# Rotary halves, stacked operands and row maxima moved by DMA, and a new order of the pair loop

## The chip, the cores and the metric

One core of one Trainium2 chip runs the whole kernel. The metric is the device time of one execution in microseconds; three executions before the change gave 3346.75, 3350.7 and 3351.81 us, median 3350.7. The profiled execution took 3334.88 us.

## The reference

The input `x` is 16 sequences of 512 tokens of 256 numbers. It is normalised per token, and two branches are computed from the normalised `xn` and added to `x`.

```python
c_q, c_kv = h @ w_down_q.T, h @ w_down_kv.T           # h = layer norm of xn with scale and bias; width 128
q, k, v   = up-projections to 16 heads of 64
q, k      = rope(q), rope(k)                          # pairs (2i, 2i+1) of each head are turned
out       = softmax(q k^T / 8) v @ w_out.T + xn       # 512 x 512 scores per head
```

The second branch assigns the 8192 tokens evenly to 8 experts (for each expert in turn the 1024 best of the tokens that are left), and adds to each token a two-layer gelu network of its expert. The turning of a pair, which the change is about, is `even*cos - odd*sin` and `even*sin + odd*cos`.

## The kernel before

Three stages follow each other: layer norm and routing scores (`layer_norm_stage`, to about 142 us), attention (`attention_stage`, to about 2899 us) and the experts (`ffn_stage`). The change is in the attention stage, and in how its weights are loaded and split in the first one.

**Tiling.** Attention walks over 16 sequences (`b`), and in each over 8 pairs of heads (`p`); `g = 8*b + p` counts pairs. A pair has its 128 rows of q and of k on the 128 partitions, 64 for each head, and the 512 tokens along the free dimension. Every engine has its own instruction list in a written-out order, and the engines meet only through semaphores. `x_order` lists the uses of the one PSUM bank `xb` (projections, routing totals and denominators), `ring` are two double banks for scores, `mb` a double bank for the maxima, `po` the one for the output of a pair.

**What one turn of the pair loop does.** It scores pair g, takes the row maxima of pair g+1 and projects pair g+2:

- *Projection.* For q and for k PE multiplies twice: with the weights (`qA`, `kA`) and with the weights whose even and odd columns are swapped (`qB`, `kB`). Each is three matmuls (`mm3`, L436 to L438), since the float32 operands are split into a rounded part and a rest. `rotate` (L878, DVE) multiplies the first with cos and the second with the signed sin, and GpSimd adds them (`sum_q` L998, `sum_k` L1005) into `qr` and `kr`.
- *Splitting.* ACT rounds `qr` and `kr` (`rounded`, L661, L662, L665; `rounded_k`, L670). The q part of a head is written twice, to its own 64 partitions of `qC` and to the other 64; the k part is written to `kA` and to `kB`. DVE and GpSimd subtract the rounded parts for the rests (`k_rest` L861, `q_rest` L866 and L991), so that two matmuls give the scores of a head.
- *Maxima.* PE forms the scores once for each query (`maxima`, L496, four steps of two matmuls), DVE reduces each step to its negated maximum (`reduce`, L870), PE transposes the eight columns (L501), and DVE spreads them into eight rows of `qD` (`row_maxima`, L884), which the scores matmul (L513, L514) adds.
- *Attention.* ACT takes exponentials (L678) of scores from PE; GpSimd adds the probability tiles two by two (`add_half`, L1012); PE multiplies with V (L524) and, with ones, sums the halves for the denominators (L534); DVE transposes these (`den_rows` L893), inverts them (`reciprocals` L897, L899) and scales the output (`normalise` L906).
- *Routing.* `route_first` and `route_second` run one step of a threshold search per pair on DVE (L741 to L821), during the first 14 sequences: the 16 pairs of two sequences hold one search, with its steps in the first twelve or thirteen of them. The counts are summed over the partitions by PE (L544, `total`) and copied by `take_total` (L732).

The first two pairs are projected in a prologue. In pair 4 PE also transposes the next sequence (L450), and in pair 5 it computes its latents (`latents`), with ACT's copies and GpSimd's rests (L986) between the two and behind the second. At a sequence's end PE does the output projection of all eight pairs (L557, 64 instructions), DVE adds it (L954), and PE makes V (`values`).

**Orders and queues.** In the pair loop PE goes: scores 0, scores 1, maxima 0, qA, maxima 1, scores 2, qB, maxima 2, scores 3, kA, total, maxima 3, kB, transpose of the maxima, three of four `times_v`, denominators, the last `times_v`. ACT rounds pair g+1 ahead of the four exponentials of pair g. The SP queue issues only a few transfers per sequence, all between DRAM and `zr`.

## Time and profile before

| what | value |
|---|---|
| median of three executions | 3350.7 us |
| profiled execution, and its span | 3334.88 us, 3333.1 us |
| PE busy | 2860.1 us (86%) |
| PE weight loads | 1791.9 us (54%) |
| DVE busy | 2280.7 us (68%) |
| ACT busy | 1463.4 us (44%) |
| GpSimd (POOL) busy | 1447.2 us (43%) |
| mean granted PE clock | 0.962 |

The span reaches from the first to the last instruction. Weight loads run beside matmuls. "L878" is line 878 of the kernel; at_rot, at_mixed and so on are the program's tiles (`xb` is at_mixed, `mb` at_maxima, `po` at_out). A bracket at the end of a timeline row gives how long the engine had been idle before, and what ended it.

### The profile page before, as it was taken

The numbers are of one execution on the slowest core, as the hardware profiler recorded it, in microseconds if no ns is written. First come the engines' busy times: TensorE is split into PE (matmuls) and PEld (weight loads), VectorE is DVE, ScalarE is ACT, GpSimd is POOL, SyncE is SP. The second block draws the span as 40 slices with busy tenths as digits, with TensorE's granted clock in tenths as the row PEclk, the third lists the DMA queues.
The fourth block names the chain that finished last, engine by engine and source line by source line (L and its number), as shares of the span: only waits on it lengthen the run. The fifth ranks groups of instructions, "written<-read, shape, count | busy, mean of one in ns | idle before, by whom it ended". The sixth has DMA issues, their size and how long they took to land. (4 is left out here: it accounts for less than half of the span.)

```text
span 3333.1 us, 40785 instructions
## 1 busy us (share of the span) xinstructions
PE 2860.1 (86%) x12466; PEld 1791.9 (54%) x12466; DVE 2280.7 (68%) x3558; ACT 1463.4 (44%) x1959; POOL 1447.2 (43%) x913
## 2 busy tenths in 40 slices
PE   3578888888888898889888989898889899789998
PEld 1244545454545454545454545454545555478887
DVE  4458685868685858586868586867677666456665
ACT  3445353535444545454544444535354545233332
POOL 2135353435353534343534343444444566544432
PEclk8779999999999999999999999999999999889999
DMA  6300000000000000000000000000000000043331
GB/s 233 139 0 7 13 7 14 7 13 7 14 7 13 7 14 7 13 7 14 7 13 1 21 1 13 7 10 11 7 13 7 13 7 13 16 132 100 126 114 39
DMA packets 77828, 100.81 MB, mean 30 GB/s; under 512 B 16688, under 2 KB 60592, under 8 KB 77360
## 3 DMA queue, kind: packets, MB, share of 16 engines
q1 hardware_dynamic: 67248, 72.97, 6.7%
q0 software_dynamic: 10368, 25.21, 2.4%
q8 instruction: 109, 1.79, 0.2%
q14 instruction: 103, 0.84, 0.1%
HBM read 64.57 MB, written 33.59 MB: 29 GB/s over the span
## 5 line engine op out<-in xcount | busy, mean ns | idle before, releaser
L1012 POOL TENSOR_TENSOR at_halves<-at_probs 128x1024 f32<-128x1024 f32 x256 | 608.1, 2376 | 531.6 <-ACT at_probs L678 438.4
L678 ACT ACTIVATE at_probs<-at_ring 128x1024 f32<-128x1024 f32 x512 | 511.7, 1022 | 628.9 <-PE at_ring L514 628.9
L870 DVE TENSOR_REDUCE at_mx<-at_maxima 128x2 f32<-128x1024 f32 x512 | 618.5, 1208 | 96.8 <-PE at_maxima L496 96.4
L496 PE MATMUL at_maxima<-at_kA,at_qC 128*128 128x512 f32 x1024 | 374.1, 448 | 149.9 <-DVE at_mx L870 121.7
L524 PE MATMUL at_out<-at_probs,at_V 128*64 128x512 f32 x2048 | 490.9, 600 | 0.0
L513 PE MATMUL at_ring<-at_qC,at_kA 128*128 128x512 f32 x1024 | 431.2, 421 | 1.1 <-issue 0.5
L514 PE MATMUL at_ring<-at_qD,at_kB 72*128 72x512 f32 x1024 | 415.3, 406 | 0.0
L991 POOL TENSOR_TENSOR at_qD<-at_qr,at_qC 64x512 fp32r<-64x512 f32 x128 | 184.4, 1440 | 462.4 <-ACT at_kA L665 462.1
L861 DVE TENSOR_TENSOR at_kA<-at_kr,at_kA 64x512 fp32r<-64x512 f32 x256 | 192.9, 754 | 245.7 <-ACT at_kA L665 227.5
L496 PEld LDWEIGHTS at_maxima<-at_kA,at_qC 128*128 128x128 f32 x1024 | 170.7, 197 | 289.2 <-DVE at_mx L870 160.1
L998 POOL TENSOR_TENSOR at_qr<-at_rot 128x512 f32<-128x512 f32 x128 | 164.2, 1283 | 285.1 <-DVE at_rot L878 285.1
L513 PEld LDWEIGHTS at_ring<-at_qC,at_kA 128*128 128x128 f32 x1024 | 200.6, 196 | 145.7 <-issue 97.0
L665 ACT CAST at_kA<-at_kr 64x512 fp32r<-64x512 f32 x256 | 157.9, 617 | 264.7 <-POOL at_kr L1005 262.7
L524 PEld LDWEIGHTS at_out<-at_probs,at_V 128*64 128x64 f32 x2048 | 136.0, 137 | 237.8 <-issue 220.4
L534 PE MATMUL at_mixed<-at_halves,ones 128*64 128x512 f32 x1024 | 241.6, 592 | 0.0
L688 ACT COPY at_V<-at_ring 128x1024 f32<-128x1024 f32 x64 | 64.9, 1014 | 389.5 <-PE at_ring L438 389.5
L557 PE MATMUL at_maxima<-at_wo,at_oT 128*128 128x256 f32 x1024 | 225.3, 381 | 0.0
L514 PEld LDWEIGHTS at_ring<-at_qD,at_kB 72*128 72x128 f32 x1024 | 201.0, 196 | 41.1
L878 DVE TENSOR_TENSOR at_rot<-at_mixed,at_cos 128x512 f32<-128x512 f32 x256 | 176.9, 691 | 58.4 <-PE at_mixed L438 52.7
L557 PEld LDWEIGHTS at_maxima<-at_wo,at_oT 128*128 128x128 f32 x1024 | 193.2, 190 | 38.6 <-issue 13.0
L1234 PE MATMUL ff_ps_o<-ff_w,ff_hh 128*128 128x256 f32 x1536 | 201.6, 283 | 9.1 <-DVE ff_hh L1325 9.1
L1234 PEld LDWEIGHTS ff_ps_o<-ff_w,ff_hh 128*128 128x128 f32 x1536 | 197.5, 188 | 19.8 <-DVE ff_hh L1325 11.4
(165 smaller groups left out, 4739.0 us busy)
## 6 DMA issues: line engine op xcount, KB each, us to landing
rows_scratch<-ln_zb SPq DMA_DIRECT2D x16, 1024.0 KB, 8.6
at_zr<-rows_scratch SPq DMA_DIRECT2D x32, 512.0 KB, 3.4
ff_raw<-in_w SPq DMA_DIRECT2D x16, 1024.0 KB, 8.2
ln_x<-in_x SPq DMA_DIRECT2D x16, 512.0 KB, 3.4
rows_scratch<-at_zr SPq DMA_DIRECT2D x16, 512.0 KB, 3.0
raw_wq<-in_wq SPq DMA_DIRECT2D x1, 1024.0 KB
raw_wk<-in_wk SPq DMA_DIRECT2D x1, 1024.0 KB
at_wo<-in_woT SPq DMA_DIRECT2D x1, 1024.0 KB
```

The lines of the kernel that those rows point to most:

```text
L496: last = T.matmul(mb[:, i], qC[:, par, head, q * P:(q + 1) * P], kA[:, par, head], start=True, stop=True)
L513: T.matmul(slot[:, head], kA[:, par, head, keys], qC[:, par, head], start=True, stop=False)
L514: last = T.matmul(slot[:, head], kB[0:DH + MROWS, par, head, keys], qD[0:DH + MROWS, par, head], start=False, stop=True)
L524: last = T.matmul(po[head * DH:(head + 1) * DH], V[:, kt, h * DH:(h + 1) * DH], probs[:, p % 2, kt, head], start=(kt == 0), stop=(kt == TQ ...
L534: last = T.matmul(xb[head * DH:(head + 1) * DH], t["ones"][:, 0:DH], halves[:, half, head], start=(half == 0), stop=(half == 1))
L557: last = T.matmul(mb[:, q // 2, (q % 2) * D:(q % 2 + 1) * D], oT[:, p, q * P:(q + 1) * P], wo[:, p], start=(p == 0 and q % 2 == 0), stop=( ...
L678: A.activation(probs[:, p % 2, kt], ring[ring_local(b, "S", p, kt) % 2][:], ACT.Exp, scale=SCALE).then_inc(ring_read, 1)
L861: V_.tensor_tensor(kA[o, par, head], kr[s], kA[s, par, head].bitcast(F32), ALU.subtract).then_inc(alo_ready, 1)
L870: V_.tensor_reduce(mx[:, 2 * j:2 * j + 2], mb[:], AX.X, ALU.max, negate=True).then_inc(m_read, 1)
L991: G.tensor_tensor(qD[0:DH, p % 2, 0], qr[0:DH], qC[0:DH, p % 2, 0].bitcast(F32), ALU.subtract).then_inc(qlo_ready, 1)
L1012: G.tensor_tensor(halves[:, half], probs[:, p % 2, 2 * half], probs[:, p % 2, 2 * half + 1], ALU.add).then_inc(halves_added, 1)
L1234: last = T.matmul(acc(q), xx, ww, start=(f == 0 and m == 0 and q % 2 == 0), stop=(f == NF - 1 and m == 2), skip_group_check=True)
```

## The change

Each head pair is projected once, and what the second projection, the second copies and the eight rows of maxima did is done by transfers from SBUF to SBUF on the SP queue.

- **Rotary.** `rotate` becomes one DVE operation with 1024 results: the projection times cos and times sin (`turns`). `cross` moves the sin half with even and odd partitions exchanged into `crossed` (two DMAs of 64 partitions by 2 KB), and `sum_k`, `sum_q` add it.
- **Stacking.** The copies of L662 and L670 become two DMAs of the same size per head (`stack`).
- **Maxima.** ACT copies the eight transposed rows (`maxima_copied`), and one DMA lays them into a single row of `qD` (`spread_maxima`); the second matmul of the scores contracts 65 rows in place of 72.
- **Order.** PE: maxima 0, k, scores 0, maxima 1, scores 1, q, scores 2, maxima 2, scores 3, (z, latents), total, maxima 3, three `times_v`, transpose of maxima, last `times_v`, denominators. ACT rounds pair g+2 behind the exponentials of pair g. The rests on DVE move with it.
- **Weights.** `wq` and `wk` lose their swapped halves.
- GpSimd adds the probability tiles in twos after the change as before it (L1012).

The diff, cut to the transfers, the waits of the scores, and the orders of PE, ACT, DVE and GpSimd:

```diff
+            def cross(n, what, g):
+                w, done, summed = (0, q_crossed, qr_ready) if what == "q" else (1, k_crossed, kr_ready)
+                sp.wait_ge(x_read, n + 1)
+                sp.sem_inc(reload, 1)
+                if not (isinstance(g, int) and g == 0):
+                    sp.wait_ge(summed, g)
+                    sp.sem_inc(reload, 1)
+                sp.dma_start(crossed[0::2, w], rot[1::2, w, 1]).then_inc(done, 16)
+                sp.dma_start(crossed[1::2, w], rot[0::2, w, 1]).then_inc(done, 16)
+            def stack(g, p, head):
+                par, s = p % 2, slice(head * DH, (head + 1) * DH)
+                o = slice((1 - head) * DH, (2 - head) * DH)
+                if not (isinstance(g, int) and g == 0):
+                    sp.wait_ge(q_stacked[head], 16 * g)
+                    sp.sem_inc(reload, 1)
+                    sp.wait_ge(k_stacked[head], 16 * g)
+                    sp.sem_inc(reload, 1)
+                sp.wait_ge(hi_ready, 2 * g + head + 1)
+                sp.sem_inc(reload, 1)
+                sp.dma_start(qC[o, par, head].bitcast(F32), qC[s, par, head].bitcast(F32)).then_inc(q_stacked[head], 16)
+                sp.dma_start(kB[0:DH, par, head].bitcast(F32), kA[s, par, head].bitcast(F32)).then_inc(k_stacked[head], 16)
+            def spread_maxima(g, p):
+                sp.wait_ge(m_copied, g + 1)
+                sp.sem_inc(reload, 1)
+                sp.dma_start(qD[DH:DH + 1, p % 2].rearrange("o h (t n) -> o (h t) n", t=TQ).bitcast(F32),
+                             mrows[:].bitcast(F32)).then_inc(m_rows, 16)
...
+                for p in range(PAIRS):
+                    g = PAIRS * b + p
+                    if not last or p + 1 < PAIRS:
+                        stack(g + 1, p + 1, 0)
+                    spread_maxima(g, p)
+                    if not last or p + 1 < PAIRS:
+                        stack(g + 1, p + 1, 1)
+                    if not last or p + 2 < PAIRS:
+                        for what in ("k", "q"):
+                            cross(x_at(xs, (what, p + 2)), what, g + 2)
...
                 slot = ring_slot(n, ring_local(b, "S", p, kt))
                 if kt == 0:
-                    pe.wait_ge(m_rows, g + 1)
+                    pe.wait_ge(m_rows, 16 * (g + 1))
                     pe.wait_ge(qlo_ready, 2 * g + 2)
-                    pe.wait_ge(kb_ready, g + 1)
+                    for head in range(2):
+                        pe.wait_ge(k_stacked[head], 16 * (g + 1))
                 keys = slice(kt * P, (kt + 1) * P)
...
+                    mxs(0)
+                    proj("k")
                     scores(b, g, p, 0)
+                    mxs(1)
                     scores(b, g, p, 1)
-                    mxs(0)
-                    proj("qA")
-                    mxs(1)
+                    proj("q")
                     scores(b, g, p, 2)
-                    proj("qB")
                     mxs(2)
                     scores(b, g, p, 3)
-                    proj("kA")
-                    if ("total", p) in X[xs[1]]:
-                        total(xs, i, p)
-                    mxs(3)
-                    proj("kB")
-                    if nxt:
-                        maxima_rows(g + 1)
                     if p == 4 and not last:
                         transpose_z(b + 1, ring_at(b, "z"))
                     if p == 5 and not last:
                         latents(b + 1, ring_at(b, "c"))
+                    if ("total", p) in X[xs[1]]:
+                        total(xs, i, p)
+                    mxs(3)
+                    for kt in range(TQ - 1):
+                        times_v(b, g, p, kt)
+                    if nxt:
+                        maxima_rows(g + 1)
                     for j in range(2):
                         if LIST_AT.get((xs[1], j)) == p:
                             earlier(xs, i, j)
-                    for kt in range(TQ - 1):
-                        times_v(b, g, p, kt)
+                    times_v(b, g, p, TQ - 1)
                     denominators(b, xs, g, p)
-                    times_v(b, g, p, TQ - 1)
...
-                    done = ring_at(b, "V") if p == 0 else ring_at(b, "S", p - 1, TQ - 1) + 1
-                    if nxt:
-                        rounded(g + 1, p + 1, 0, done)
-                        rounded(g + 1, p + 1, 1, None)
-                        rounded_k(p + 1)
+                    after = not last or p + 2 < PAIRS
                     exps(b, g, p, 0)
                     exps(b, g, p, 1)
                     exps(b, g, p, 2)
                     exps(b, g, p, 3)
+                    if after:
+                        rounded(g + 2, p + 2, 0, ring_at(b, "S", p, TQ - 1) + 1)
+                    if nxt:
+                        maxima_copied(g + 1)
+                    if after:
+                        rounded(g + 2, p + 2, 1, None)
...
             def rotate(n, what, g):
                 dve.wait_ge(x_full, n + 1)
-                q = what[0] == "q"
-                if what[1] == "A" and not (isinstance(g, int) and g == 0):
-                    dve.wait_ge(qr_ready if q else kr_ready, g)
-                V_.tensor_tensor(rot[:, (0 if q else 2) + (what[1] == "B")], xb[:], (sin if what[1] == "B" else cos)[:],
+                if not (isinstance(g, int) and g == 0):
+                    dve.wait_ge(qr_ready if what == "q" else kr_ready, g)
+                V_.tensor_tensor(rot[:, 0 if what == "q" else 1], xb[:].unsqueeze(1).broadcast_to([P, 2, S]), turns[:],
                                  ALU.mult).then_inc(x_read, 1)
...
                     route_first(i, xs, last_two, PAIRS * odd + p)
-                    if nxt:
-                        k_rest(g + 1, p + 1, 0)
-                        k_rest(g + 1, p + 1, 1)
-                        q_rest(g + 1, p + 1)
                     if p:
                         den_rows(xs, g - 1, p - 1)
+                    if nxt:
+                        k_rest(g + 1, p + 1, 1)
                     red(0)
-                    turn("qA")
+                    turn("k")
+                    red(1)
+                    turn("q")
                     if p:
                         reciprocals(xs, g - 1, p - 1)
-                    red(1)
-                    if p:
                         normalise(b, last, g - 1, p - 1)
-                    turn("qB")
                     red(2)
-                    turn("kA")
                     if ("total", p) in X[xs[1]]:
                         take_total(xs, p)
+                    if nxt:
+                        q_rest(g + 1, p + 1)
                     red(3)
-                    turn("kB")
-                    if nxt:
-                        row_maxima(g + 1, p + 1)
+                    if ahead:
+                        k_rest(g + 2, p + 2, 0)
                     route_second(i, xs, last_two, PAIRS * odd + p)
...
                         q_rest(g + 1, p + 1)
                     add_half(b, xs, g, p, 0)
                     if ahead:
-                        sum_q(x_at(xs, ("qB", p + 2)), g + 2)
+                        sum_k(g + 2)
+                        sum_q(g + 2)
                     add_half(b, xs, g, p, 1)
-                    if ahead:
-                        sum_k(x_at(xs, ("kB", p + 2)), g + 2)
```

## Rows read from the trace of the kernel before

**Rows 1.** Timeline of DVE, the denominators' transposes: start, duration, engine, line, operation

```profile
1253.97 0.71 DVE L893 STREAM_TRANSPOSE at_rec<-at_mixed 128x512 f32<-128x512 f32 x1
...
1306.88 0.70 DVE L893 STREAM_TRANSPOSE at_rec<-at_mixed 128x512 f32<-128x512 f32 x1
...
1347.54 0.70 DVE L893 STREAM_TRANSPOSE at_rec<-at_mixed 128x512 f32<-128x512 f32 x1
...
1380.22 0.72 DVE L893 STREAM_TRANSPOSE at_rec<-at_mixed 128x512 f32<-128x512 f32 x1 [2.33 <-PE at_mixed L534]
...
1425.58 0.71 DVE L893 STREAM_TRANSPOSE at_rec<-at_mixed 128x512 f32<-128x512 f32 x1
...
2616.06 0.71 DVE L893 STREAM_TRANSPOSE at_rec<-at_mixed 128x512 f32<-128x512 f32 x1
...
2632.56 0.71 DVE L893 STREAM_TRANSPOSE at_rec<-at_mixed 128x512 f32<-128x512 f32 x1
```

**Rows 2.** Timeline of PE in one pair with routing

```profile
1350.90 0.39 PE L436 MATMUL at_mixed<-at_cl,at_wq 128*128 128x512 f32 x1
...
1351.13 0.39 PE L437 MATMUL at_mixed<-at_cl,at_wq 128*128 128x512 f32 x1
...
1352.23 0.73 PE L496 MATMUL at_maxima<-at_kA,at_qC 128*128 128x512 f32 x2 [0.47 <-DVE at_mx L870]
...
1357.92 2.80 PE L524 MATMUL at_out<-at_probs,at_V 128*64 128x512 f32 x12
...
1360.55 1.89 PE L534 MATMUL at_mixed<-at_halves,ones 128*64 128x512 f32 x8
...
1362.26 1.03 PE L524 MATMUL at_out<-at_probs,at_V 128*64 128x512 f32 x4
```

**Rows 3.** Timeline of DVE, two operations that follow each other

```profile
1292.89 1.19 DVE L870 TENSOR_REDUCE at_mx<-at_maxima 128x2 f32<-128x1024 f32 x1
...
1294.00 0.68 DVE L906 TENSOR_TENSOR at_oT<-at_out,at_rec 128x512 f32<-128x512 f32 x1
```

**Rows 4.** Groups of DVE instructions: shapes, count, busy us, mean ns, idle before

```profile
L884 DVE TENSOR_TENSOR at_qD<-at_maxima,at_own 8x1024 fp32r<-8x1024 f32 x128 | 155.7, 1216 | 4.8 <-PE at_maxima L501 0.8
...
L763 DVE TENSOR_TENSOR at_rt_ge<-at_rt_v,at_rt_cand 128x448 f32<-128x448 f32 x77 | 100.7, 1308 | 2.6
```

**Rows 5.** Timelines of GpSimd and of DVE at the same moment

```profile
1284.57 1.26 POOL L991 TENSOR_TENSOR at_qD<-at_qr,at_qC 64x512 fp32r<-64x512 f32 x1 [0.73 <-ACT at_kA L665]
...
1284.61 1.70 DVE L763 TENSOR_TENSOR at_rt_ge<-at_rt_v,at_rt_cand 128x448 f32<-128x448 f32 x1
```

**Rows 6.** Timeline of PE from one sequence into the next

```profile
1208.80 14.08 PE L557 MATMUL at_maxima<-at_wo,at_oT 128*128 128x256 f32 x64
...
1229.19 0.47 PE L513 MATMUL at_ring<-at_qC,at_kA 128*128 128x512 f32 x1
...
1232.91 0.99 PE L496 MATMUL at_maxima<-at_kA,at_qC 128*128 128x512 f32 x2 [1.43 <-DVE at_kA L861]
```

**Rows 7.** Groups of GpSimd and ACT instructions

```profile
L1012 POOL TENSOR_TENSOR at_halves<-at_probs 128x1024 f32<-128x1024 f32 x256 | 608.1, 2376 | 531.6 <-ACT at_probs L678 438.4 <-PE at_mixed L438 92.6
...
L998 POOL TENSOR_TENSOR at_qr<-at_rot 128x512 f32<-128x512 f32 x128 | 164.2, 1283 | 285.1 <-DVE at_rot L878 285.1
...
L662 ACT CAST at_qC<-at_qr 64x512 fp32r<-64x512 f32 x256 | 158.1, 618 | 3.0
```

**Rows 8.** DMA issues: what, queue, count, KB each, median us to landing

```profile
ident<-in_ident SPq DMA_DIRECT2D x1, 64.0 KB, 1.8
...
ln_x<-in_x SPq DMA_DIRECT2D x16, 512.0 KB, 3.4
...
ff_b<-in_b SPq DMA_DIRECT2D x8, 128.0 KB, 4.2
```

**Rows 9.** Timeline of the SP queue: start and duration of a transfer's issue

```profile
1224.27 0.40 SPq L422 DMA_DIRECT2D rows_scratch<-at_zr  x1
```

**Rows 10.** Timeline of DVE, the rests of the query weights

```profile
123.05 2.28 DVE L138 TENSOR_TENSOR at_wq<-raw_wq,at_wq 128x2048 fp32r<-128x2048 f32 x1
```

138 lines of the change are left out of this document (71 added, 67 removed).

## Prediction

> **What bounds the kernel now.** I read the busy shares first: PE 86% of the span, DVE 68%, ACT and GpSimd under 45%. That names PE, but the attention stage, from about 142 to 2899 us, is one loop run 128 times, so I took its period next, from the timeline of DVE by the transpose that reads the denominators, once per pair [rows 1]. In a sequence with routing the first three intervals take 52.9 us (1253.97 to 1306.88), 17.6 each. The next two, with the next sequence's transposes and latents, take 40.7; the two after that 32.7; and the interval that crosses into the next sequence 45.4. That is 171.6 us for a sequence. Without routing the plain interval is 16.5 (2616.06 to 2632.56). So routing, which is DVE work alone, costs 1.1 us per pair: the loop is a ping-pong of PE and DVE, and where routing runs, DVE sets its pace. The timeline of PE inside a pair says the same: its second maxima step waits 0.47 us for DVE's reduction of the first [rows 2]. At the boundary PE does 14.1 us of output projection without a pause, then makes V until 1229.19, and four matmuls into the next pair it meets a wait for the rests of the keys, 1.43 us [rows 6]; at 1232.91 two matmuls that take 0.73 us elsewhere take 0.99, a slower clock behind the idle time.
>
> **What a plain pair costs after the change.** Prices first. PE passes a 512-column matmul every 0.23 us (1350.90 to 1351.13), three `times_v` in 2.63 us, and the denominators in 1.71 [rows 2], so the last `times_v` in 0.87. PE loses six projection matmuls, 1.4 us per pair. DVE starts an operation some 0.08 us before the row of the one ahead ends: a 1024-column reduction takes 1.11 to 1.15 us of its time and a 512-column operation 0.6 [rows 3]. It loses the spreading of the maxima, 1.22 us for 1024 results [rows 4], and the two merged rotations (1024 results from PSUM and SBUF, the form of that row) cost 2.3 us against 2.4 for the four single ones. DVE also splits, scales and routes as before.
>
> Now the order, with t = 0 where PE has finished the denominators of the pair before. DVE: denominators' transpose to 0.85, `k_rest` 1.45, first reduction 2.6, turn k 3.75, second reduction 4.9, turn q 6.05, the two reciprocal steps 6.95, `normalise` 7.55, third reduction 8.7. PE has done both projections, all scores and three maxima steps by about 7.5 and waits. The fourth maxima step starts at 8.8 and ends at 9.4; then come three `times_v`, the maxima's transpose (0.2), a `times_v` (0.87) and the denominators (1.7): 14.8. PE's own work in a pair is 13.1 us, so it idles for 1.4 ahead of the fourth step. I add 0.4 for hand-overs, of the size of the waits there [rows 2]: **15.2 us** against 16.5 without routing.
>
> With routing, DVE must finish its list too. After the third reduction: total 0.2, `q_rest` (DVE) to 9.5, fourth reduction to 10.8. Then `k_rest` of pair g+2 waits for ACT, and here the chain is long: the sum of q may overwrite `qr` only after that `q_rest`, so GpSimd adds from 9.55 to 10.85 (1.28 us [rows 7]), ACT makes two casts of 0.62 [rows 7] to 12.15. Behind the sum GpSimd starts its second `add_half`, 2.38 us [rows 7], to 13.2. What that does is in the trace [rows 5]: a DVE comparison with both inputs in SBUF that takes 0.62 alone took 1.70 when GpSimd had begun an addition 0.04 us earlier, to 0.48 us after that addition ended, which is its own length. So `k_rest` runs at 13.2 to 13.85. The second half of routing takes 0.75. By then GpSimd is in its `q_rest` (1.26 us, to 15.1), which holds the comparison back again; it and its reduction end at 16.5. **16.7 us** against 17.6. If `k_rest` were not held, it would be 16.0; both ends are kept. (The Trainium skill's page "SBUF — State Buffer", section "Who interferes with whom", has it that a DVE instruction with two SBUF inputs and a GpSimd instruction that reads SBUF exclude each other for the whole instruction. By that rule the new place of `k_rest`, beside the long addition, is a loss that the diff does not show; the trace agrees [rows 5]. Were only DVE's two-port modes excluded, the 16.0 would hold, some 50 us less in all.)
>
> **The transfers.** Nine DMAs per pair have no row before. The nearest are loads into SBUF: 64 KB landed after 1.8 us, 512 KB after 3.4, and 128 KB spread from DRAM to all partitions after 4.2 [rows 8]. Between the first two, 128 KB comes to 2.0 us, which I take; 1.8 and 4.2 are the bounds. Issuing one holds SP for 0.40 us [rows 9], so nine take 4 us of 15, and SP is not a bound; its waits stand in the order in which they come true. What they must meet: q's sin half, turned at 6.05, crosses by 6.05 + 0.75 (wake-up and two issues) + 2.0 = 8.8, ahead of the 9.55 that `q_rest` sets anyway. The stacked q of head 0 follows the casts: 12.15 + 0.15 + 2.0 = 14.3, and the next pair's first maxima wants it at 15.2. The row of maxima: transposed at 12.2, copied by 12.8, behind two issues, landed by 15.7, wanted at 16.5. All are hidden, by 0.8 to 0.9 us. The second head's parts are wanted 6 us into the pair. ACT loses four casts and gains one small copy, off the path.
>
> **Pairs 4 to 7.** In pair 4 the transposes (1.9 us) fall mostly into PE's idle 1.4, but `take_total` and so `q_rest` come later: 17.4. In pair 5 the latents (2.8 us) make it 18.3. ACT's copy of the latents stands behind the copy of the maxima and the second rounding, so GpSimd delivers the rest of `cl` some 3 us into pair 6, where the projection now stands ahead of the scores: 17.9, where it was covered before. Pair 7 is 15.2. So 35.7 against 40.7 and 33.1 against 32.7 [rows 1].
>
> **The boundary.** Output projection 14.2 and V 6.2 stay [rows 6]. The first pair now finds its operands rounded and stacked a sequence end ago: no 1.43 us wait and no slower clock. It has no reciprocals, so PE sets it: 13.1 + 0.4, and the same chain over the transfers gives 13.4; I take 13.9. With 0.2: 34.5 against 45.4, a gain of 10.9, the largest single term.
>
> **Sum.** A sequence with routing: 3 × 16.7 + 35.7 + 33.1 + 34.5 = 153.4 against 171.6, 18.2 less. I take 18.1 for all 14 of them (the odd ones have fewer routing pairs): 253. The last boundary 11. The last two sequences, without routing: eight plain pairs at 1.3, pairs 4 and 5 at 5.0 less, pair 6 and 7 0.4 more: 15. The first pair of all starts without the wait and slow clock: 8, and the prologue with four projections in place of eight: 3. In the first stage, half of the q and k weights' rounding and rests (2.28 us for a rest now [rows 10]): 3. Together 293. From the profiled 3334.9 (span 3333.1) that is 3042; the median of the runs is 15.8 above the profiled one, so 3350.7 − 293 = **3058 us**.
>
> **Rivals.**
> - *Slower transfers, still a gain.* If a 128 KB transfer among eight others lands in L us, the loop over q's crossing, sum, casts and stacking takes 9.55 + 2L. It passes 15.2 at L = 2.8. At L = 3.5 it is 16.55: 42 unrouted pairs lose 1.35, 70 routed ones about 0.75, and 16 first pairs 2.4: +147, 3205 us. For it speaks the 4.2 [rows 8]; against it the 1.8 and 3.4. (The Trainium skill, "DMA: Bandwidth & Descriptors", section "Anatomy of one DMA", estimates 2.0 us and a byte for each 1/436e3, so 2.3 here; by it this rival is out.)
> - *The order gains nothing under routing.* If DVE's list with its locks is as long as now, 17.6, about 70 pairs lose their 0.9 to 1.0: +70, 3128 us.
> - *Slower than before.* Same loop as the first rival: it decides alone from where its period eats everything. The forecast's periods are 17.0 on average in pairs 1 to 7 and 13.9 in the first, so 128 × period = 293 + 7 × 16 × 17.0 + 16 × 13.9 gives 18.9 us, L = 4.7. At L = 5 it is 19.55, +376: 3434 us. Its place: PE waiting ahead of the first maxima for the stacked q. Only the 4.2 row comes near, and those loads read one short row 128 times.
>
> **Chances.** Forecast 0.58, slow transfers 0.17, no gain under routing 0.15, slower 0.07, and 0.03 that several small losses leave it within 0.2% (about what a measurement of this kernel tells from no change). So faster 0.90, same 0.03, slower 0.07. The range: below, 16.0 for the routed pairs (−50) and boundaries without hand-overs (−20), 2985; above, the first rival, 3200.
>
> **What would show it.** The denominators' transposes every 16.7 us with routing and 15.2 without, and 34.5 over the boundary; transfers landing near 2.0 us; PE's wait ahead of the fourth maxima step released by DVE's reduction; `k_rest` at 1.2 us where GpSimd's addition runs; a PE wait for `cl` in pair 6. PE waiting for DMA ahead of the first maxima would mean that the first or the last rival holds; DVE without idle time in routed pairs, the second. The prediction is wrong if the period is off by more than 1 us, or the boundary by more than 3.

## The result, and the profile after

The changed kernel takes 3295.0 us (median of 4 runs, 3290.1 to 3296.6) against 3351.3 us (3346.8 to 3352.9) for the kernel before on the same chip: a ratio of 0.984, interval 0.982 to 0.987. It is faster, by 56 us: a gain clear of the noise, though under 2%. The forecast was 3058 us, 293 us less, and its range ended below at 2985 and above at 3200. The sign was right; four fifths of the gain did not come.

Two lines of the changed kernel's page and one window over its attention stage (columns: busy time and instructions of each engine, the granted TensorE clock, DMA share, GB/s):

```profile
PE 2758.6 (84%) x11698; PEld 1711.9 (52%) x11698; DVE 2229.7 (68%) x3174; ACT 1172.8 (36%) x1575; POOL 1468.7 (45%) x913
...
PEclk8779998999999999988999999989999889899999
```

```profile
204.00:2860.00 2656.00, 2274.01 (x8915) 1311.95 (x8914) 1890.27 (x2576) 966.27 (x1275) 1264.28 (x727) 0.92 0.23 60
```

and the same window of the kernel before:

```profile
204.00:2899.00 2695.00, 2372.29 (x9696) 1392.47 (x9694) 1942.77 (x2962) 1260.08 (x1662) 1247.20 (x729) 0.98 0.03 10
```

TensorE lost 781 matmuls in this stage, some 180 us at 0.23 us each, as the change says, but its busy time fell by 98 us only. The column after the engines points to where the rest went: the granted clock fell from 0.98 of full speed to 0.92, and the page has the `times_v` at 579.7 us for 490.9, with as many matmuls (2048). The clock has two levels, 1.2 and 2.4 GHz, so 0.92 is a mean over stretches at either.

As before the change, I took the period of the loop from the transpose that reads the denominators (now L940). VectorE's timeline in an even sequence (start, duration, engine, line, operation; in brackets the idle time ahead and who ended it), the rows that answer to [rows 1]:

```profile
1208.14 0.72 DVE L940 STREAM_TRANSPOSE at_rec<-at_mixed 128x512 f32<-128x512 f32 x1 [0.31 <-DVE at_rt_cnt L820]
1226.73 0.72 DVE L940 STREAM_TRANSPOSE at_rec<-at_mixed 128x512 f32<-128x512 f32 x1 [0.31 <-DVE at_rt_cnt L820]
1243.81 0.72 DVE L940 STREAM_TRANSPOSE at_rec<-at_mixed 128x512 f32<-128x512 f32 x1 [0.31 <-DVE at_rt_cnt L820]
1260.88 0.72 DVE L940 STREAM_TRANSPOSE at_rec<-at_mixed 128x512 f32<-128x512 f32 x1 [0.31 <-DVE at_rt_cnt L820]
1277.45 0.72 DVE L940 STREAM_TRANSPOSE at_rec<-at_mixed 128x512 f32<-128x512 f32 x1 [0.31 <-DVE at_rt_cnt L820]
1298.83 0.72 DVE L940 STREAM_TRANSPOSE at_rec<-at_mixed 128x512 f32<-128x512 f32 x1 [0.31 <-DVE at_rt_cnt L820]
1317.02 0.72 DVE L940 STREAM_TRANSPOSE at_rec<-at_mixed 128x512 f32<-128x512 f32 x1 [0.39 <-PE at_mixed L587]
1334.16 0.72 DVE L940 STREAM_TRANSPOSE at_rec<-at_mixed 128x512 f32<-128x512 f32 x1 [1.91 <-PE at_mixed L587]
```

All 127 such intervals, by their place in a sequence, are what the rest of this document compares. The table is worked out from the starts of those rows: means over the seven even and the seven odd sequences with routing (0 to 13; the last boundary of them, where the code changes, is left out of its mean), the last two sequences and the rest in sums.

```
us                        even sequences                 odd sequences
               first  2+3   4+5   6+7   boundary   first  2+3   4+5   6+7   boundary | seq. 0-13 | seq. 14+15
before          17.4  35.5  40.9  32.7  45.4       17.7   36.0  40.0  30.3  45.7     |  2387.7   |  268.3
forecast        16.7  33.4  35.7  33.1  34.5       16.7   33.4  35.7  33.1  34.5     |  2134.7   |  242.3
after           19.3  34.3  37.3  36.6  35.6       18.5   35.1  36.2  36.8  41.1     |  2309.5   |  318.6
```

The forecast's sum for the profiled execution was 3042 us, and the profiled one of after took 3290.1: 248 us more. They lie almost wholly in the loop: 174.8 in sequences 0 to 13, 76.3 in the last two. What comes before the first of these rows (213.8 us; forecast 214.4) and behind the last (446.4; 448.7) was right. Inside the loop three places stand out: the pairs 6 and 7 (3.5 and 3.7 us), the boundary out of an odd sequence (6.6), and the two sequences without routing. The first interval of a sequence (2.6 and 1.8) is smaller and comes further down.

**The pairs 6 and 7.** TensorE's timeline over the seventh interval of an odd sequence of the changed kernel, from the last score of the pair on, and the window of that interval:

```profile
1487.89 0.39 PE L567 MATMUL at_ring<-at_qD,at_kB 65*128 65x512 f32 x1
1490.02 0.94 PE L548 MATMUL at_maxima<-at_kA,at_qC 128*128 128x512 f32 x2 [1.74 <-DVE at_mx L925]
1490.90 4.21 PE L577 MATMUL at_out<-at_probs,at_V 128*64 128x512 f32 x12
1495.03 0.27 PE L553 MATMUL at_maxima<-ident,at_mx 128*8 128x128 f32 x1
1495.23 1.08 PE L577 MATMUL at_out<-at_probs,at_V 128*64 128x512 f32 x4
1496.14 1.89 PE L587 MATMUL at_mixed<-at_halves,ones 128*64 128x512 f32 x8
```

```profile
1481.00:1498.10 17.10, 15.20 (x56) 7.35 (x57) 12.36 (x14) 6.63 (x9) 8.86 (x5) 0.90 0.15 47
```

The wait ahead of the fourth maxima step is there, 1.74 us, released by VectorE's third reduction, as forecast (1.4). What was not forecast stands in the row behind it: twelve `times_v` take 4.21 us, where the same twelve took 2.80 before [rows 2]. The granted clock of the interval is 0.90. The interval is 17.1 to 17.2 us in all seven odd sequences, where neither TensorE's list at full clock nor VectorE's (12.4 us busy) asks for more than 15.5; in four of the seven even sequences it is 17.1 or 18.5. In the other three it is 15.5, at a clock of 1.00 and with the same wait ahead (1.62 us): the wait alone does not decide whether the clock falls. Counted over the pairs inside the sequences 0 to 13 (98 intervals without the boundaries), the granted clock is below 0.96 in 65 of them; in the kernel before in 1.

**The odd boundary.** SyncE's queue (SPq, its DMA issues) where an even and where an odd sequence ends, and TensorE at the second of these places:

```profile
1680.95 0.41 SPq L467 DMA_DIRECT2D rows_scratch<-at_zr  x1
1682.17 0.51 SPq L433 DMA_DIRECT2D at_qC<-at_qC  x1
...
1843.64 0.41 SPq L467 DMA_DIRECT2D rows_scratch<-at_zr  x1
1848.45 0.51 SPq L433 DMA_DIRECT2D at_qC<-at_qC  x1
```

```profile
1847.52 0.39 PE L489 MATMUL at_ring<-at_wv,at_cl 128*128 128x512 f32 x1
1850.70 0.73 PE L548 MATMUL at_maxima<-at_kA,at_qC 128*128 128x512 f32 x2 [2.80 <-DMA at_qC<-at_qC]
...
1852.22 0.63 PE L567 MATMUL at_ring<-at_qD,at_kB 65*128 65x512 f32 x1
1852.64 0.63 PE L566 MATMUL at_ring<-at_qC,at_kA 128*128 128x512 f32 x1
1853.07 0.63 PE L567 MATMUL at_ring<-at_qD,at_kB 65*128 65x512 f32 x1
```

At the second SyncE issues the store of one sequence, jumps to the top of the loop, and issues its next transfer 4.8 us later. That transfer stacks the q that the first maxima step wants, so TensorE stands for 2.80 us, and 1.5 us behind that, from 1852.22 on, its matmuls start 0.42 to 0.43 us apart instead of 0.23. Where the even sequence ends there is no jump, 1.2 us lie between the same two issues, and the boundary takes 35.6 us; the forecast was 34.5. The loop jumps six times among these sequences (4.6 to 4.8 us each time). Out of sequence 13 the code runs on without a jump, and that boundary takes 35.1.

**The last two sequences.** The DMA issues of the changed kernel (size, median from issue to landing), first in sequences 0 to 13, then in a window over the last two:

```profile
at_crossed<-at_rot SPq DMA_DIRECT2D x448, 128.0 KB, 2.0
at_qC<-at_qC SPq DMA_DIRECT2D x224, 128.0 KB, 2.2
at_kB<-at_kA SPq DMA_DIRECT2D x224, 128.0 KB, 2.4
```

```profile
at_crossed<-at_rot SPq DMA_DIRECT2D x52, 128.0 KB, 7.7
at_qC<-at_qC SPq DMA_DIRECT2D x26, 128.0 KB, 2.3
at_zr<-rows_scratch SPq DMA_DIRECT2D x2, 512.0 KB, 13.4
order_scratch<-token_ids,at_rt_ge POOLq DMA_INDIRECT x61, 8.3
```

The transfers land in 2.0 us, as forecast, while they are alone. In the last two sequences GpSimd issues the 64 indirect writes of the routing order, four in a pair, and the transfers that cross q and k, issued behind them, land after 7.7 us. The stacking transfers of the same size keep a median of 2.3, as half of them are issued ahead of a pair's writes. The waits of the same window name what that does: GpSimd's sums wait for the crossing (total, times, longest).

```profile
POOL at_kr L1048 <- DMA at_crossed<-at_rot: 62.5, 11, 9.1
```

(The Trainium skill, "DMA: Bandwidth & Descriptors", section "Issuing engines are not separate DMA queues", has it that DMAs started by different engines end on the same 16 DMA engines and interleave there. The rows agree, with 7.7 us for 2.0.)

### The profile page after: what moved, and what is told of

It reads as the page before. It is cut to its first block and busy times, and to the rows that moved or that the text cites. A ratio compares the mean times of both kernels' runs of the same rounds, so it can differ in the third digit from the quotient of the medians.

```text
span 3288.3 us, 41638 instructions
## 1 busy us (share of the span) xinstructions
PE 2758.6 (84%) x11698; PEld 1711.9 (52%) x11698; DVE 2229.7 (68%) x3174; ACT 1172.8 (36%) x1575; POOL 1468.7 (45%) x913
## 5 line engine op out<-in xcount | busy, mean ns | idle before, releaser
L729 ACT ACTIVATE at_probs<-at_ring 128x1024 f32<-128x1024 f32 x512 | 525.2, 1026 | 831.5 <-PE at_ring L567 831.5
L577 PE MATMUL at_out<-at_probs,at_V 128*64 128x512 f32 x2048 | 579.7, 695 | 0.0
L548 PE MATMUL at_maxima<-at_kA,at_qC 128*128 128x512 f32 x1024 | 378.6, 453 | 193.7 <-DVE at_mx L925 176.1
L916 DVE TENSOR_TENSOR at_kA<-at_kr,at_kA 64x512 fp32r<-64x512 f32 x256 | 343.1, 1340 | 261.5 <-ACT at_kA L721 254.0
L567 PE MATMUL at_ring<-at_qD,at_kB 65*128 65x512 f32 x1024 | 431.1, 421 | 0.0
L548 PEld LDWEIGHTS at_maxima<-at_kA,at_qC 128*128 128x128 f32 x1024 | 180.1, 202 | 368.7 <-DVE at_mx L925 229.3
L932 DVE TENSOR_TENSOR at_rot<-at_mixed,at_turns 128x1024 f32<-128x1024 f32 x256 | 313.6, 1225 | 69.0 <-PE at_mixed L489 59.2
L718 ACT CAST at_qC<-at_qr 64x512 fp32r<-64x512 f32 x256 | 157.9, 617 | 459.9 <-POOL at_qr L1042 456.8
L567 PEld LDWEIGHTS at_ring<-at_qD,at_kB 65*128 65x128 f32 x1024 | 210.3, 205 | 50.5
L1042 POOL TENSOR_TENSOR at_qr<-at_rot,at_crossed 128x512 f32<-128x512 f32 x128 | 162.2, 1268 | 124.2 <-DVE at_qD L921 87.8
L1035 POOL TENSOR_TENSOR at_qD<-at_qr,at_qC 64x512 fp32r<-64x512 f32 x128 | 213.3, 1666 | 1.7 <-ACT at_kA L721 1.5
L1048 POOL TENSOR_TENSOR at_kr<-at_rot,at_crossed 128x512 f32<-128x512 f32 x128 | 169.5, 1324 | 62.5 <-DMA at_crossed<-at_rot 62.5
```

The costliest lines, as they stand in the source:

```text
L548: last = T.matmul(mb[:, i], qC[:, par, head, q * P:(q + 1) * P], kA[:, par, head], start=True, stop=True)
L567: last = T.matmul(slot[:, head], kB[0:DH + 1, par, head, keys], qD[0:DH + 1, par, head], start=False, stop=True)
L577: last = T.matmul(po[head * DH:(head + 1) * DH], V[:, kt, h * DH:(h + 1) * DH], probs[:, p % 2, kt, head], start=(kt == 0), stop=(kt == TQ ...
L729: A.activation(probs[:, p % 2, kt], ring[ring_local(b, "S", p, kt) % 2][:], ACT.Exp, scale=SCALE).then_inc(ring_read, 1)
L916: V_.tensor_tensor(kA[o, par, head], kr[s], kA[s, par, head].bitcast(F32), ALU.subtract).then_inc(alo_ready, 1)
L932: V_.tensor_tensor(rot[:, 0 if what == "q" else 1], xb[:].unsqueeze(1).broadcast_to([P, 2, S]), turns[:], ALU.mult).then_inc(x_read, 1)
```

## The experiments

All are edits of the changed kernel unless said otherwise. Theory A was that TensorE's granted clock falls behind its new idle stretches and that this is the main loss; its rivals are with each run. "Ratio" is to the kernel before on the same chip, whose median was 3339 to 3347 us in the four groups; runs of different groups are compared by it. Where I compare intervals, each kernel has one profiled execution, and runs of one kernel spread by up to 1%: the loop's sums carry that much. The intervals of several ratios meet or overlap that of the changed kernel (0.982 to 0.987), and there the evidence is the place that changed, not the total. The spread itself follows the clock: the four runs of one kernel below took 3277.9 us at a mean granted clock of 0.938, and 3311.0, 3312.2 and 3312.7 at 0.928.

### Single edits: which waits were on the path

**SyncE's issues ahead of the jump.** The next pair's stack and spread are issued at the end of a pair's turn, ahead of the wait for the store.

```diff
                     g = PAIRS * b + p
-                    if not last or p + 1 < PAIRS:
-                        stack(g + 1, p + 1, 0)
-                    spread_maxima(g, p)
-                    if not last or p + 1 < PAIRS:
-                        stack(g + 1, p + 1, 1)
...
+                    if not last or p + 2 < PAIRS:
+                        stack(g + 2, p + 2, 0)
+                    if not last or p + 1 < PAIRS:
+                        spread_maxima(g + 1, p + 1)
+                    if not last or p + 2 < PAIRS:
+                        stack(g + 2, p + 2, 1)
                 sp.wait_ge(out_done, b + 1 + OUT0)
```

> The changed kernel (3295 us) with the SP queue's stacking and maxima transfers issued at the end of the turn before, so ahead of the wait for the output addition and of the loop's jump at every second sequence. Theory A, SP's jump back to the loop's head costs it some 3.6 us in which the next stacking is not issued, and PE waits for it with a clock drop behind the wait: the seven boundaries from an odd into an even sequence fall from 41.1 to about 35.6 us, 38 us in all, so about 3257 us. Rival B, the wait at that boundary is DVE's or PE's own jump: these boundaries stay at 41 and the time at 3295.

3274.3 us, ratio 0.980 (0.977 to 0.984). The odd boundary is 36.7 us instead of 41.1, everything else within 0.5 us, except that the clock falls in other pairs now and then. The sequences 0 to 13 take 2281.6 us, 28 less, and six boundaries at 4.4 account for 26; the seventh, without a jump, was 35.1 before and is 35.1 now. The cause of the longer odd boundary is shown by its place. Theory A had counted seven such boundaries at 5.5, and so 38 us; the ratio alone (14 us less, its interval overlapping) would not tell.

**The scatters behind the loop.** All 64 indirect writes of the order are issued when the last pair is done.

```diff
-                        scatter_order(range(NT * (k - 1) // (2 * PAIRS - 1), NT * k // (2 * PAIRS - 1)) if k else ())
+                        assert k >= 0
...
             each_pair(pool, body)
+            scatter_order(range(NT))
```

> The changed kernel with all 64 indirect scatters of the token order issued behind the last pair instead of four per pair in the last two sequences. Theory A, the crossing transfers queue behind the scatters' small writes (they landed after 9 us there, 2.0 elsewhere): with none about, they land after 2.0 us and the plain pairs of the last two sequences take 15.2 to 15.5 us in place of 23.8 and 17.5; the scatters then stand alone behind the loop and cost some 64 x 1.27 = 81 us or, if their writes are the limit, up to 150. Rival B, the pairs are long there for another reason: they stay above 17. The total says nothing by itself; by A 3225 + 81 to 150, so 3305 to 3375.

One execution: 3311.6 us, since the scatters, now alone, take 74 us behind the loop. The last two sequences take 261.7 us instead of 318.6, and the crossing transfers land as in the others:

```profile
at_crossed<-at_rot SPq DMA_DIRECT2D x52, 128.0 KB, 2.0
```

So 57 of the 76 us there are the scatters'. This edit also takes GpSimd's own time for issuing them out of the pairs (0.96 to 1.37 us each); that the landings are the larger part is read from the waits above, 62.5 us in all, which are 0.2 here. The other 19 are for the most part the clock: pairs that I had at 15.2 us take 17.2 at a granted clock of 0.90. Moving the scatters is no gain: they cost more alone than beside the pairs.

**VectorE's rest of k behind the routing step.**

```diff
-                    if ahead:
-                        k_rest(g + 2, p + 2, 0)
                     route_second(i, xs, last_two, PAIRS * odd + p)
+                    if ahead:
+                        k_rest(g + 2, p + 2, 0)
```

> The changed kernel with the rests of the keys of pair g+2 (head 0) on DVE behind the routing step in place of ahead of it. Theory A, DVE sets the pace of a routed pair, 1.4 us idle for ACT's rounding and 1.0 held by GpSimd's addition: routing fills the idle time, a routed pair falls from 17.1 to about 16.3, some 77 pairs, 60 us, 3235 us. Rival B, the routing step's own operations with two SBUF inputs are then held by the same addition and nothing is gained beyond 0.2 us per pair: 3280 to 3295 us.

3273.6 us, ratio 0.981 (0.976 to 0.986). The fourth and fifth interval together fall from 37.3 and 36.2 to 34.3 us. The routed pairs do not fall to 16.3 as theory A had it: they take 17.1, and VectorE's busy time between 204 and 2790 us rises from 1862.1 to 1957.1, which is how rival B had it, that GpSimd's addition then holds routing's own operations. The loop's sum is 34 us less, but its profiled execution is the fastest of four that spread from 3257.5 to 3288.7; by the ratios it is 12 us, within the noise.

**VectorE's third reduction ahead of the reciprocals.** This takes TensorE's wait ahead of the fourth maxima step away.

```diff
+                    red(2)
                     if p:
                         reciprocals(xs, g - 1, p - 1)
                         normalise(b, last, g - 1, p - 1)
-                    red(2)
```

> The changed kernel with DVE's third reduction ahead of the reciprocals and the scaling of the output instead of behind them. Theory A, PE's idle 1.6 us ahead of the fourth maxima step is part of the loop: the step starts 1.6 us sooner, the first product with V then waits about 1 us for the scaling, so a pair gains 0.6 to 0.7 where PE closes the loop; with routing DVE's list is as long as before, so only unrouted pairs and part of the routed ones gain: 20 to 50 us, 3245 to 3275 us. Rival B, the list of DVE alone sets the pace: no change, 3295 us.

3266.5 us, ratio 0.976 (0.972 to 0.980), in theory A's range. The seventh interval is 15.1 us at full clock in the odd sequences and 15.7 in four of the even ones; the routed intervals are longer by 0.3 (17.35 for 17.07), since VectorE's list, which sets them, is not shorter. Intervals below 0.96: 36 of 98.

### The clock, tested by useless work

If TensorE's clock is the cause, then work that nobody needs, put into the idle stretch, must make the kernel *faster*. The four score matmuls of the last key tile are issued twice; the second time writes the same result.

```diff
-                for head in range(2):
+                for head in (0, 1, 0, 1) if kt == TQ - 1 else (0, 1):
                     T.matmul(slot[:, head], kA[:, par, head, keys], qC[:, par, head], start=True, stop=False)
```

> The changed kernel with the four score matmuls of the last key tile issued twice (useless work of about 0.93 us per pair on TensorE, in the stretch ahead of the fourth maxima step where TensorE otherwise stood idle for 1.62 to 1.75 us). Theory A (a granted clock that falls behind idle stretches of TensorE costs 1.6 us in each pair without routing): the idle ahead of the fourth maxima step shrinks to 0.8 us or less, the interval of the seventh pair falls from 17.14 (clock 0.90) to about 15.5 (clock 1.00) in nearly all 14 sequences, the first pair of a sequence from 18.5 to about 17.3; 14 x (1.6 + 1.2) = 40 us less, 3255 us. Theory B (the clock follows the amount of work, not the gap, or the added work is itself on the path): the seventh pair stays at 17.1 or grows by 0.3 to 0.9, the kernel needs 3295 to 3400 us.

3262.4 us, ratio 0.978 (0.973 to 0.983), against 0.984 (0.982 to 0.987) without: 506 more matmuls in the stage, and less time, 21 us by the ratios (whose intervals touch), 42 in the sequences 0 to 13 of the profiled executions. All four of its runs have a granted clock of 0.947 to 0.955, all four of the changed kernel 0.913 to 0.919. The same stretch of the same interval of the same sequence as above, and its window:

```profile
1461.13 0.39 PE L567 MATMUL at_ring<-at_qD,at_kB 65*128 65x512 f32 x1
1462.33 0.73 PE L548 MATMUL at_maxima<-at_kA,at_qC 128*128 128x512 f32 x2 [0.81 <-DVE at_mx L925]
1462.99 2.79 PE L577 MATMUL at_out<-at_probs,at_V 128*64 128x512 f32 x12
```

```profile
1453.30:1468.80 15.50, 14.53 (x60) 7.73 (x61) 12.38 (x14) 6.63 (x9) 8.92 (x5) 1.00 0.17 52
```

The idle is 0.81 us instead of 1.74, the twelve `times_v` take 2.79 us instead of 4.21, the interval 15.50 instead of 17.10. The idle stretch was not filled to nothing, VectorE's busy time is the same to 0.02 us, and the fourth maxima step starts at the same distance from the start of the interval (9.0 us): only the clock is different. It is so throughout: in the seventh intervals of the 14 sequences, the changed kernel idles for 1.62 to 1.75 us and its twelve `times_v` take 3.99 to 4.49 us in eleven of them, 2.80 in three; with the scores doubled it idles for 0.69 to 0.82 and they take 2.80 in all 14. (The first interval of an even sequence, which theory A wanted at 17.3 too, stayed at 19.3.) Both levels are in the rows: matmuls of 512 columns start 0.23 us apart in [rows 2] and 0.43 at 1852.64 above. (The Trainium skill, "TensorE: Matmul & The Clock Gate", section "Wait — 56ns, not 53.3ns?", gives 0.427 us at 1.2 GHz and 0.216 at 2.4 GHz from start to start for 512 columns; these rows agree at 0.43, and at 0.23 are some 7% above it.)

The control is the same edit in the kernel *before* the change, which has its idle time in shorter pieces (no stand of 1.5 us or more inside the pairs of sequences 0 to 13, against 1.3 per pair after) and ran at a granted clock of 0.98.

> The kernel before the change, with the four score matmuls of its last key tile issued twice. Theory A (the useless work helps only through the clock, and the kernel before the change ran at 0.98 to 1.00 anyway): nothing gained, 3340 to 3400 us, the ratio 1.00 to 1.02. Theory B (the gain of 33 us in the changed kernel came of something else that the doubling moves, such as the order of buffers): 3300 to 3320 us here too.

3484.4 us, ratio 1.043 (1.040 to 1.047). There the four matmuls cost 9.6 us in a sequence, over their own price of 8 × 0.93 = 7.4; the clock now fell here too in some pairs (17 of 98 intervals). I had allowed up to 1.02, so theory A's size missed, on the side away from theory B. The doubling itself brings nothing. The control is not the same stretch, as the kernel before has no such wait at this place; that the gain came through the clock rests on the rows of the changed kernel above.

### Why single gains did not add

**The three edits together** (SyncE, rest of k, third reduction):

> The three separate edits together: SyncE issues the next stack and the spread of the maxima ahead of its wait for the store; VectorE's k_rest stands behind the second part of routing; VectorE's third reduction stands ahead of the reciprocals and the normalising. Theory A (each takes a different wait away): the gains add, 21 + 22 + 28 = 71 us below the changed kernel's 3295, 3224 us, odd-to-even boundary 36.6 us, seventh pair 15.1 us, mean clock 0.95. Theory B (the second and third edit gain through the same clock, so that only one of them counts): 3245 to 3255 us.

3295.9 us, ratio 0.987 (0.983 to 0.991): no better than without them. Both theories missed. Each edit does its work (boundaries 34.8 and 36.3, seventh interval 15.1 in the odd sequences), but 58 of 98 intervals are below 0.96 (65 in the changed kernel, 36 with the third reduction alone), in other places than before. (Its lines stand 4 further down: L491 is L487, L944 is L940, L552 is L548.) TensorE's timeline in the first interval of sequence 1, ahead of the projection of k, and that interval's window:

```profile
378.74 0.80 PE L491 MATMUL at_mixed<-at_cl,at_wk 128*128 128x512 f32 x1 [2.15 <-DVE at_rec L944]
379.34 0.63 PE L492 MATMUL at_mixed<-at_cl,at_wk 128*128 128x512 f32 x1
379.76 0.63 PE L493 MATMUL at_mixed<-at_cl,at_wk 128*128 128x512 f32 x1
```

```profile
377.97:398.07 20.10, 16.53 (x57) 9.62 (x57) 16.47 (x21) 6.54 (x9) 8.45 (x5) 0.83 0.20 56
```

This is the second idle place, which the change made too: the projection of k now stands second in the pair and waits until the denominators' transpose has emptied its PSUM tile. The matmuls behind it start 0.43 us apart.

**The three edits and the useless scores:**

> The three edits together and, besides, the four score matmuls of the last key tile issued twice. Theory A (what the clock costs is still there in the first and third pair of a sequence, 18.2 to 20.0 us at 0.83 to 0.91): those fall to 17.3, some 14 x 2 = 28 us below the three edits alone. Theory B (with the reduction ahead, TensorE no longer waits at the fourth maxima step, so that the work doubled is on the path): 0.5 to 0.9 us more per pair, 60 to 115 us above the three edits alone.

3325.7 us, ratio 0.995 (0.992 to 0.997). Rival B, which had the doubled work on the path where the third reduction stands ahead, was nearer, though it had named 60 to 115 us: it is 30 us above the three edits. The clock was not repaired either (61 of 98), as the idle that is left is elsewhere.

**The three edits and ScalarE's latents ahead of its rounding in the sixth pair:**

```diff
+                    if p == 5 and not last:
+                        latent(b + 1, ring_at(b, "c"), x_at(xs, ("q", PAIRS - 1)) + 1)
                     if after:
                         rounded(g + 2, p + 2, 0, ring_at(b, "S", p, TQ - 1) + 1)
...
-                    if p == 5 and not last:
-                        latent(b + 1, ring_at(b, "c"), x_at(xs, ("q", PAIRS - 1)) + 1)
```

> The three edits together and, besides, ScalarE's copy of the latent ahead of its rounding of k in the sixth pair. Theory A (TensorE's wait for the latent at L487, 41.7 us in 15 times, is on the path): the sixth and seventh interval together fall by 1.5 to 2.8 us in each sequence, 20 to 35 us below the three edits alone. Theory B (rounding comes later by the copy and VectorE's k_rest behind it with it, which gives the gain back): within 8 us of the three edits alone.

3311.6 us, ratio 0.988 (0.981 to 0.994; its runs spread from 3278 to 3313). The sixth and seventh interval gain 2.4 us in the even sequences (34.4 for 36.8), but the fourth and fifth lose 1.9 to 2.7, since the roundings and VectorE's rest of k behind them come later. It is a move of time, not a gain; on the sum, the runs do not tell it from nothing.

**Both idle places filled, SyncE's issues ahead.** Besides the scores, the first maxima step's two matmuls are issued three times over (0.9 us, ahead of the projection of k):

```diff
-                for i in range(2):
+                for i in (0, 1, 0, 1, 0, 1) if j == 0 else (0, 1):
                     q = 2 * (j % 2) + i
```

> SyncE's issues ahead of its wait for the store, the last key tile's scores issued twice, and besides the first maxima step's two matmuls issued three times over (0.9 us more useless work ahead of TensorE's wait for the latent's projections, 1.7 us of idle in each pair, 3.5 us in the first of a sequence). Theory A (idle ahead of the projection of k also lets the clock fall): the first interval of an even sequence falls from 19.3 (clock 0.84) to about 17.5; with SyncE's 14 to 20 us, 3262 - 20 - 14 = about 3228 us. Theory B (this second place does not matter, or its work is on the path): 3245 us, or up to 3300 where 0.4 us or more is added per pair.

3230.2 us, ratio 0.966 (0.963 to 0.970). Theory A, to 2 us in the sum, though not in each place: 11 of 98 intervals are below 0.96; the first of an even sequence is 17.2 to 19.8, 18.3 in the mean, where I had 17.5; and the boundaries are 1.2 to 1.4 us longer than with SyncE's edit alone.

**SyncE's issues, rest of k behind, only the scores filled; and the same with both places filled:**

> SyncE's issues ahead, VectorE's k_rest behind routing, and the last key tile's scores issued twice. Theory A (with the clock kept up by the useless work, the gains of single waits do add): fourth to sixth interval fall by some 3 us per sequence as with k_rest alone (16.1 + 17.6 + 18.4 instead of 18.5 + 19.2 + 17.3), boundary 36.6 instead of 41.4: 3262 - 42 - 20 = 3200 us. Theory B (the edits disturb one another through the clock as in the three edits together): intervals at 0.91 or 0.83 show in over a quarter of the pairs, 3250 to 3300 us.

> As the run before it, and the first maxima step's matmuls three times over as well. Theory A: as that run, less 1.5 us for the first interval of each sequence, about 3185 us. Theory B (more work on TensorE is now on the path): 20 to 60 us above that run.

3282.6 us (ratio 0.982, 0.979 to 0.986; 53 of 98 below 0.96) and 3240.2 us (0.969, 0.966 to 0.972; 9 of 98). The one missing place of useless work is worth 42 us. For the first, theory B holds. For the second neither does: the clock is up, yet the kernel needs 55 us more than I gave it, since the fourth and fifth interval (38.1 and 37.3) do not show the gain of the edit of k here. They are 3.8 and 3.0 us longer than with that edit alone, and the useless work in two pairs is 3.7 us: where that edit had made TensorE the limit, it stands on the path.

**Where the useless work should not stand.** I left out the tripled maxima step in the last pair.

```diff
-                for i in (0, 1, 0, 1, 0, 1) if j == 0 else (0, 1):
+                for i in (0, 1, 0, 1, 0, 1) if j == 0 and p < PAIRS else (0, 1):
```

> The kernel with SyncE's issues ahead and both places of useless work, without the one in the last pair of a sequence, where TensorE has work enough. Theory A (there the useless work stood on the path): the boundary returns to 35.5 and 36.6 us from 36.7 and 38.0, some 13 x 1.3 = 17 us less, about 3213 us, and the clock stays as it was. Theory B (that work is what keeps the clock in the first pair of the next sequence): the first interval is back at 18.5 to 19.5, 3230 to 3240 us.

3236.4 us, ratio 0.967 (0.964 to 0.971): no change within the runs. Both theories missed, and that the time lies in B's range is luck, as the first interval did not change (18.3 and 17.3). The boundary stayed at 36.7 and 37.9; the interval across a boundary holds the *first* pair's useless work too, and that one I had kept. What was dropped sat in the seventh interval of odd sequences (15.8 to 15.5).

**The third reduction ahead (in place of filling that stretch), the maxima step tripled:**

> SyncE's issues ahead, VectorE's third reduction ahead of the reciprocals (which takes TensorE's wait at the fourth maxima step away in place of filling it), and the first maxima step's matmuls three times over outside the last pair. Theory A (the idle ahead of the projection of k is the second place where the clock falls): the intervals at 0.91 and 0.83 of the first three pairs (18.7 to 20.1) become 17.35, about 3266 - 20 - 25 = 3220 us. Theory B (the clock falls elsewhere with this order): 3240 to 3270 us.

3236.3 us, ratio 0.968 (0.964 to 0.971); 15 of 98 below 0.96. The first three intervals of odd sequences are 17.3 to 18.2 at full clock, as A has it; the first of the even ones is still below 0.96 in five of seven, and the kernel's time is 16 us above A's.

**The three edits that gave nothing together, and the maxima step tripled:**

> The three edits together (3296 us, intervals of 17.4 to 20.1 at 0.83 to 1.00 in the same places), and the first maxima step's matmuls three times over outside the last pair. Theory A (the three gains did not add because the clock fell in the idle ahead of the projection of k): intervals at full clock nearly everywhere, 3200 to 3230 us. Theory B (they did not add because the waits overlap): 3290 us or more.

3224.5 us, ratio 0.964 (0.961 to 0.968), the lowest of all, in theory A's range. The place that was shown for the three edits alone, in this kernel:

```profile
374.32 0.51 PE L491 MATMUL at_mixed<-at_cl,at_wk 128*128 128x512 f32 x1 [1.23 <-DVE at_rec L944]
```

```profile
373.55:390.96 17.41, 14.78 (x61) 8.10 (x61) 16.37 (x21) 6.53 (x9) 8.42 (x5) 1.00 0.23 65
```

17.41 us at full clock against 20.10 at 0.83, with four matmuls more. In the sequences 0 to 13:

```
                                        us       against after   below 0.96, of 98
after                                   2309.5                   65
SyncE's issues ahead                    2281.6   -27.9           68
rest of k behind routing                2275.4   -34.1           58
third reduction ahead                   2284.1   -25.4           36
all three                               2300.2    -9.3           58
all three, maxima step tripled          2227.5   -82.0           11
scores doubled alone                    2267.4   -42.1           16
```

The single gains sum to 87.4 us (by the ratios to 53). Together they give 9.3 while the clock falls, and 82.0 when useless work keeps it up. One edit, which only adds work, is worth 72.7 us here, so the clock is what the three edits together had lost most by.

That 82.0 comes so near to 87.4 is luck, and it does not show that the three gains add. Useless work brings the changed kernel 42.1 with no wait removed, so part of the 82.0 is clock that it lacked as well. And by place the gains are not the same. Rest of k alone gained in the fourth and fifth interval (34.3 for 37.3 and 36.2); with all three and the maxima step tripled these take 37.3 and 35.8. At a granted clock of 1.00 the fifth interval of an even sequence takes 17.6 us with rest of k alone (six of seven), 19.3 with the third reduction alone (all seven) and 19.3 with all three and nothing doubled (the two of seven at 1.00). In the odd sequences of the last kernel, at 1.00 in the fourth interval too, it takes 19.5 for 17.6, twice the 0.93 us of its useless work. So the edits do stand in each other's way there, with the clock up. With the clock kept up on both sides, rest of k loses 4.1 us in one pair of runs (2249.7 for 2245.6, beside the scores doubled) and gains 7.6 in the other (2227.5 for 2235.1). Why the fifth interval behaves so was not taken apart.

## Why the prediction was wrong, step by step

The gap is 248 us between the forecast and the profiled execution: 175 in sequences 0 to 13, 76 in the last two.

- **The plain pair, 15.2 us.** Its order was right, one term missing. The idle ahead of the fourth maxima step was put at 1.4 us and measured 1.74; where the clock held, the interval was 15.5. But I let TensorE wait there and priced all behind it at full clock. It takes 17.1 to 17.2 at 0.90. The warning stood in my own first paragraph, two slow matmuls behind a 1.43 us wait [rows 6], and I used it only for the boundary, as something that would go away. This is the step that cost most: the pairs 6 and 7 are 3.5 and 3.7 us over, some 50 us in 14 sequences, and most of the last two sequences' other 19 us is this. Doubling the scores gave 42 us back; with the two idle places attended to the loop ran 60 to 82 us shorter, SyncE's 28 included.
- **The routed pair, 16.7 us.** Measured 17.07 at full clock and 17.20 at 0.90: nearly right, and the one place where the clock costs almost nothing, because VectorE's list sets the interval. Both halves of its argument hold. VectorE and GpSimd in such a pair:

```profile
1383.55 1.65 DVE L916 TENSOR_TENSOR at_kA<-at_kr,at_kA 64x512 fp32r<-64x512 f32 x1 [1.38 <-ACT at_kA L721]
...
1389.05 0.69 DVE L916 TENSOR_TENSOR at_kA<-at_kr,at_kA 64x512 fp32r<-64x512 f32 x1
```

```profile
1382.30 2.35 POOL L1055 TENSOR_TENSOR at_halves<-at_probs 128x1024 f32<-128x1024 f32 x1
```

  The rest of k of the first head takes 1.65 us, that of the second 0.69; the first begins while GpSimd's addition runs and ends 0.55 us after it, so it is held as forecast, though for longer than the 1.2 us that I had named. (The Trainium skill, "SBUF — State Buffer", section "Who interferes with whom", was the rule that spoke for 16.7 and against 16.0. The rows agree with it.)
- **The first interval of a sequence** was priced as any other. It is 18.5 and 19.3 us: routing's first steps stand ahead of VectorE's transpose, TensorE waits up to 3.5 us for it ahead of the projection of k, and runs at half clock behind. Some 2.2 us in 14 sequences, 31 us. With that idle filled it was 17.1 to 17.5 in the odd sequences and 18.3 in the mean of the even ones.
- **Pairs 4 and 5, 35.7 us:** 37.3 and 36.2. The wait for ScalarE's cast of k at L916 was in my chain for a routed pair and not for these two; with it out of the way they took 34.3.
- **Pairs 6 and 7, 33.1 us:** 36.6 and 36.8, and 33.6 and 32.8 with the scores doubled. So the size was right and the clock was not. The wait for `cl` is there: 15 times, 41.7 us in all, up to 4.6.
- **The transfers, 2.0 us:** right in sequences 0 to 13 (2.0, 2.2 and 2.4 for 128 KB). I priced them by loads that had the DMA engines for themselves [rows 8] and never asked what else the last two sequences send. 57 us. (The Trainium skill, "DMA: Bandwidth & Descriptors", section "Anatomy of one DMA", fits 2.0 us and the bytes over 436e3 for transfers that GpSimd starts: an estimate of 2.3 us for 128 KB. Those measured here are started by SyncE and lie on both sides of it.)
- **SP is not a bound.** True as a share and wrong as a sentence: nine issues took 5.0 us, not 4, of a pair, but I looked only at the time of issuing, not at where the queue stands when the loop jumps. 4.4 us in each of the six boundaries with a jump, 26 us; the run had 28.
- **The boundary, 34.5 us:** 35.6 where nothing but its own work is there, so the largest single gain, 10.9, came to 9.8.
- **The sum:** 18.1 for all 14 sequences took the even sequence's 171.6 for both kinds; over the 14, the kernel before takes 170.6 in the mean. With periods of 153.4 I should have taken 17.2, 241 instead of 253: 12 us by arithmetic alone.

The rivals: none of them happened. The first came true in the last two sequences, by other traffic and not by the transfers' own number; "no gain under routing" gave 3128 and had the right place for the wrong amount. I gave no chance at all to a slower clock, the case that did happen, and a rise of TensorE's price behind a wait would have been worth its own rival: the two unrouted pairs of 14 sequences and the 15 of the last two, 43 at 1.6 us, are 69 us, for which [rows 6] had the evidence.

What stays open: with the clock at 0.98 and all edits in, the sequences 0 to 13 still take 2227.5 us, 93 over the forecast. By place it is the boundary (1.2 and 2.9 us a sequence, of which the useless work is some 1.2), the routed pairs (0.7 to 1.2 each, of which the third reduction ahead is 0.3) and the 12 us above; I did not take these apart further. Nor do the rows give a rule for when the clock falls: the kernel with the scores doubled and the one with all three edits have as many stands of TensorE of 1.5 us and more (0.86 and 0.85 per pair), and yet 16 and 58 intervals below 0.96.

## What to carry to other kernels

When a change takes work off TensorE, the idle time that it leaves must be priced twice: once as time, once as half speed for what follows, wherever the trace shows a slow matmul behind a wait. If single edits gain and their sum does not, look at the granted clock of each interval as well as for waits that overlap, and test it with a few useless matmuls in the idle stretch, with the same edit in a kernel at full clock as the control. Both causes can be there at once: compare the intervals that ran at full clock in either kernel before calling the gains additive. And price a transfer by the traffic of its own stage, and a queue by where it stands when the loop jumps, not by its busy share.
